# Gather indices kept on chip, an eight-slot ring, and the iota row in PSUM, in a message-passing kernel

## The diff under test

The ring of gathered rows gets eight slots in place of four. All 112 x 14 index columns are loaded once, in two transfers, and stay in SBUF for all phases; the reloads by SyncE and their waits are gone. GpSimd's loop over turns is written out in full: every batch of every phase has its own 14 gathers with constant addresses and constant waits. One pair of semaphores for each slot counts the gathers through all phases. The fp32 iota row that the one-hot comparisons read lies in a free part of a PSUM bank in place of SBUF.

```diff
-SLOTS = 4
+SLOTS = 8
+B_FIRST = 4
...
-def b_gathers(J, k, b, h):
+def b_gathers(ph, J, k, b, h):
 
     n = B_PART if h == 0 else BG - B_PART
     missing = BG - b_steps(b) if h == 1 else 0
-    return J * (16 * n * (K // SLOTS)) + 16 * (n * (k // SLOTS + 1) - missing)
+    earlier = ph * (BT * n - (BG - BGL if h == 1 and k == K - 1 else 0))
+    return J * (16 * n) + 16 * (earlier + n - missing)
...
-    src_idx = sb("src_idx", [P, SLOTS, BG], I32)
+    src_idx = sb("src_idx", [P, BNB * BG], I32)
     ring = sb("ring", [P, SLOTS, BG, D])
...
-    iota1 = sb("iota1", [P, P])
...
+    iota1 = ps_row[:, 2 * P:3 * P]
...
-        for s in range(SLOTS):
-            sp.dma_start(src_idx[:, s, :], src[:, s * BG:(s + 1) * BG]).then_inc(idx_loaded[s], 16)
+        for s, (k0, k1) in enumerate([(0, B_FIRST), (B_FIRST, BNB)]):
+            sp.dma_start(src_idx[:, k0 * BG:k1 * BG], src[:, k0 * BG:k1 * BG]).then_inc(idx_loaded[s], 16)
...
             def body(J, k, b):
-                s = k % SLOTS
-                if not (ph == 2 and isinstance(J, int) and J == BT - 1 and k >= K - SLOTS):
-
-                    for h in range(2):
-                        sp.wait_ge(gathered[ph][s][h], b_gathers(J, k, b, h))
-                        sp.sem_inc(load_begun, 1)
-                    ahead = k - (K - SLOTS) if is_int(J, BT - 1) and k >= K - SLOTS else b + SLOTS
-                    sp.dma_start(src_idx[:, s, :], src[:, bass.ds(ahead * BG, BG)]).then_inc(idx_loaded[s], 16)
...
-            def body(J, k, b):
-                s = k % SLOTS
-                pool.wait_ge(idx_loaded[s], J * (16 * (K // SLOTS)) + 16 * (ph * BNB // SLOTS + k // SLOTS + 1))
+            for b in range(BNB):
+                s = b % SLOTS
+                if ph == 0 and b in (0, B_FIRST):
+                    pool.wait_ge(idx_loaded[0 if b == 0 else 1], 16)
 
                 pool.wait_ge(extracted, b + (ph * BNB + 1))
-                pool.sem_inc(turn_begun, 1)
                 for g in range(b_steps(b)):
                     pool.indirect_dma_start(ring[:, s, g, :], None, table,
-                                            bass.IndirectOffsetOnAxis(src_idx[:, s, g:g + 1], 0)
-                                            ).then_inc(gathered[ph][s][g >= B_PART], 16)
-
-            turns(pool, body, lambda: None)
+                                            bass.IndirectOffsetOnAxis(src_idx[:, b * BG + g:b * BG + g + 1], 0)
+                                            ).then_inc(gathered[s][g >= B_PART], 16)
...
-        v.tensor_copy(iota1[:, :], iota_i[:, :])
+        v.tensor_copy(iota1, iota_i[:, :])
...
-                v.tensor_tensor(hot[:, q], iota1[:, :].unsqueeze(1).to_broadcast([P, BG, P]),
+                v.tensor_tensor(hot[:, q], iota1.unsqueeze(1).to_broadcast([P, BG, P]),
                                 end_rel[:, bass.ds(b, 1), :].rearrange("p b g -> p (b g)").unsqueeze(2)
                                 .to_broadcast([P, BG, P]), ALU.is_equal)
-                v.tensor_scalar(hot_head[:, q, :], iota1[:, :], head_rel[:, bass.ds(b, 1)], None, ALU.is_equal)
+                v.tensor_scalar(hot_head[:, q, :], iota1, head_rel[:, bass.ds(b, 1)], None, ALU.is_equal)
```

More of the change, by code:

```diff
@@ L918, in build_by_batch @@
     ps_t, ps_o, ps_ms = ps[0:2], ps[2:4], ps[0:4]
-    idx_loaded = [sem(f"b_idx_loaded{s}") for s in range(SLOTS)]
+    iota1 = ps_row[:, 2 * P:3 * P]
+    idx_loaded = sem2("b_idx_loaded")
     tables_loaded, weights_loaded = sem("b_tables_loaded"), sem("b_weights_loaded")
     ea_loaded = sem2("b_ea_loaded")
-    gathered = [[[sem(f"b_gathered{ph}_{s}_{h}") for h in range(2)] for s in range(SLOTS)] for ph in range(3)]
-    turn_begun, load_begun, store_begun = sem("b_turn_begun"), sem("b_load_begun"), sem("b_store_begun")
+    gathered = [[sem(f"b_gathered{s}_{h}") for h in range(2)] for s in range(SLOTS)]
+    store_begun = sem("b_store_begun")
     prep, consts_made, consts_set, spread, table_step = (sem("b_prep"), sem("b_consts_made"), sem("b_consts_set"),
@@ L1505, in body @@
                         h, g1 = (0, B_PART) if g == 0 else (1, b_steps(b))
-                        dve.wait_ge(gathered[ph][s][h], b_gathers(J, k, b, h))
+                        dve.wait_ge(gathered[s][h], b_gathers(ph, J, k, b, h))
                         if ph == 0:
```

## What the kernel has to compute

```python
def _L0_gnn_ref(x, edge_index, edge_attr, W1, b1, W2, b2, Ws, bs, Wn, bn):
    src, dst = (edge_index[0], edge_index[1])
    h = jax.nn.relu(edge_attr @ W1.T + b1)
    w = h @ W2.T + b2
    msg = w * x[src]
    agg = jax.ops.segment_sum(msg, dst, num_segments=x.shape[0])
    return jax.nn.relu(x @ Ws.T + bs + agg @ Wn.T + bn)

def _sage_pool_layer(x, src, dst, Wp, bp, Ws, Wn, b, n_nodes):
    m = jax.nn.relu(x @ Wp + bp)
    msgs = m[src]
    agg = jax.ops.segment_max(msgs, dst, num_segments=n_nodes)
    agg = jnp.where(jnp.isfinite(agg), agg, 0.0)
    return x @ Ws + agg @ Wn + b

x = _layernorm(x + _L0_gnn_ref(x, edge_index, edge_attr_17, ...))
h = _l2norm(jax.nn.relu(_sage_pool_layer(x, src, dst, Wp1, bp1, Ws1, Wn1, b1, n)))
h = _l2norm(_sage_pool_layer(h, src, dst, Wp2, bp2, Ws2, Wn2, b2, n))
x = _layernorm(x + h)
```

## The kernel as it stood

| | |
|---|---|
| time, median of 3 | 6457.54 us (6448.23 to 6462.13) |
| span of the profiled execution | 7536.7 us |
| GpSimd (POOL) busy | 4861.6 us (65%), x4697 |
| TensorE (PE) busy | 3691.8 us (49%); in the first 2600 us 1986.98 us |
| VectorE (DVE) busy | 2923.7 us (39%) |
| ScalarE (ACT) busy | 886.2 us (12%) |

### Its profile

How to read it: one execution, slowest core, us unless ns; L and a number is a source line. 1 busy time by engine, 2 the same in 40 slices (tenths; PEclk the granted TensorE clock), 3 DMA queues, 4 the chain that set the end, 5 groups by cost and what they waited for, 6 DMA issues and landing times.

```text
span 7536.7 us, 67188 instructions
## 1 busy us (share of the span) xinstructions
PE 3691.8 (49%) x17082; PEld 3115.9 (41%) x17082; DVE 2923.7 (39%) x7981; ACT 886.2 (12%) x2351; POOL 4861.6 (65%) x4697
## 2 busy tenths in 40 slices
PE   5777877778787842433333433442333233332333
PEld 3656666666665632333233423332222233222332
DVE  3334443444443433333333433342333343343344
ACT  1222222222222210000000000000000000000000
POOL 6666666666665557766667776657666767666665
PEclk7566666666666665565655655665555555655556
DMA  2222222222222211211222221211111212212121
GB/s 54 44 48 49 49 49 48 49 49 49 49 49 47 48 44 40 47 42 41 43 43 44 47 44 40 47 41 38 40 42 40 44 42 49 43 40 43 40 44 44
DMA packets 339477, 338.07 MB, mean 45 GB/s; under 512 B 239145, under 2 KB 241550, under 8 KB 339230
## 3 DMA queue, kind: packets, MB, share of 16 engines
q0 software_dynamic: 150048, 230.77, 15.3%
q1 hardware_dynamic: 189182, 105.01, 5.1%
HBM read 289.86 MB, written 45.56 MB: 45 GB/s over the span
## 4 chain that ended last, share of the span: by engine, by line
another core or an unknown queue 47%; PE 23%; issue 13%; DVE 9%; POOL 4%; ACT 3%; DVEq 0%; DMA 0%; SPq 0%; ACTq 0%; POOLq 0%
PE b_ps L1118 7%; PE b_ps L1111 7%; PE b_ps L1137 5%; DVE b_ring L1515 5%; POOL b_ring L1090 4%; PE b_ps L1150 1%; PE b_ps L1172 1%; PE b_ps L1160 1%; DVE b_node_new L1445 1%; DVE b_held L1409 1%; ACT b_held_in L1311 1%; PE b_ps L1162 0%; ACT b_w_sb L1300 0%; DVE b_bn L1436 0%
## 5 line engine op out<-in xcount | busy, mean ns | idle before, releaser
L1090 POOL DMA_INDIRECT b_ring<-b_m_tab,b_src_idx x3126 | 3225.5, 1032 | 1639.9 <-issue 991.9
L1090 POOL DMA_INDIRECT b_ring<-x_rows,b_src_idx x1563 | 1635.1, 1046 | 978.4 <-issue 522.2
L1137 PE MATMUL b_ps<-b_ring,b_hot 128*128 128x96 f32 x9378 | 1764.1, 374 | 186.5 <-DVE b_rows_out L1419 99.2
L1137 PEld LDWEIGHTS b_ps<-b_ring,b_hot 128*128 128x128 f32 x9378 | 1727.7, 288 | 227.0 <-DVE b_rows_out L1419 123.8
L1515 DVE SCALAR_TENSOR_TENSOR b_ring<-b_ring,b_keep_b 128x96 f32<-128x96 f32 x4353 | 1394.0, 320 | 629.7 <-issue 168.7
L1150 PE MATMUL b_ps<-b_held_in,b_hot_head 128*128 128x96 f32 x672 | 205.4, 399 | 1957.5 <-ACT b_held_in L1311 1361.8
L1150 PEld LDWEIGHTS b_ps<-b_held_in,b_hot_head 128*128 128x128 f32 x672 | 136.3, 253 | 2035.9 <-ACT b_held_in L1311 1419.9
L1118 PEld LDWEIGHTS b_ps<-b_w2a_sb,b_hT 97*128 97x128 f32 x3126 | 674.2, 307 | 410.8 <-ACT b_hT L1291 201.3
L1419 DVE TENSOR_TENSOR b_rows_out<-b_ps,b_head_add 128x96 f32<-128x96 f32 x336 | 85.5, 254 | 1901.0 <-ACT b_head_add L1315 1066.9
L1118 PE MATMUL b_ps<-b_w2a_sb,b_hT 97*128 97x96 f32 x3126 | 675.5, 394 | 131.3 <-ACT b_hT L1291 81.7
L1394 DVE TENSOR_TENSOR b_hot<-b_iota,b_end_rel 128x1792 f32<-128x1792 f32 x336 | 680.4, 2025 | 0.4 <-issue 0.2
(11 more groups left out here) (81 smaller groups left out, 2033.9 us busy)
## 6 DMA issues: line engine op xcount, KB each, us to landing
b_ring<-b_m_tab,b_src_idx POOLq DMA_INDIRECT x3126
b_ring<-x_rows,b_src_idx POOLq DMA_INDIRECT x1563
b_agg_tab<-b_rows_out SPq DMA_DIRECT2D x336, 48.0 KB
b_ea_sb<-b_ea SPq DMA_DIRECT2D x112, 136.0 KB
b_agg<-b_agg_tab SPq DMA_DIRECT2D x39, 336.0 KB
b_m_tab<-b_m_sb SPq DMA_DIRECT2D x26, 336.0 KB
b_self_tab<-b_self_out SPq DMA_DIRECT2D x26, 336.0 KB
b_self_in<-b_self_tab SPq DMA_DIRECT2D x26, 336.0 KB
```

The source lines that it names most:

```text
L1090: pool.indirect_dma_start(ring[:, s, g, :], None, table, bass.IndirectOffsetOnAxis(src_idx[:, s, g:g + 1], 0)).then_inc(gathered[ph][s][g ...
L1137: mm = nc.tensor.matmul(ps_agg[:, 0:D], hot[:, q, g, :], ring[:, s, g, :], start=g == 0, stop=g == b_steps(b) - 1)
```

## On the chip

New time over old: 0.9311, so faster.

The kernel with the change takes 6,010.93 us (median of 4, 6,008.28 to 6,019.83) against 6,454.45 us before: a ratio of 0.9311, 95% interval [0.9298, 0.9324]. In a later comparison on another chip it took 5,998.71 us (median of 5), a ratio of 0.9296 [0.9284, 0.9309].

What follows compares the result with a forecast made beforehand. GpSimd's one-after-another gathers were taken to bound the kernel. From the 6,457 us timed, the 434 us excess goes, leaving 6,023 us; with 40 us given back the forecast was 6,060 us, range 5,940 to 6,240 us.

Steps and rivals of the forecast that it cites:

- GpSimd bounds, at 0.94 + 0.30 us a gather: GpSimd issues the gathers one after another; 4,689 of them at 1.247 us need 5,847 us.
- The gather beside the comparison stands still: A gather starting inside VectorE's 2.03 us one-hot comparison, both inputs in SBUF, takes 2.56 us and ends only after it.
- The excess of 434 us: GpSimd's gather busy time, 4,861 us, over 4,426 us for undisturbed gathers; nearly all was expected to go.
- Floor, excess, phase boundaries, start and tail: Kernel before: 5,847 us of gathers, 434 us excess, 128.5 us at boundaries, some 60 us start and tail: about 6,470 us.
- The 507 and 466 us of slot waits: GpSimd's further waits for a free slot, said to belong mostly to the profiled execution; eight slots worth little of what is timed.
- 40 us given back: First phase turns bound by TensorE, 17.7 us a batch against 17.5 us for fourteen gathers; 40 us of gain lost.
- The fused steps of the scan: VectorE's scan steps, also with two SBUF inputs, were said to stretch no gather beside them.
- Written-out GpSimd code as the way to slower: Unrolled GpSimd program of 336 batches waits for instructions: 0.11 us more a gather, 516 us, about 6,540 us; chance of slower 0.04.

## Looking back

### Why the prediction was right

Predicted were 6,060 us with a range of 5,940 to 6,240 us; measured were 6,010.93 us, and 5,998.71 us in a second comparison. The cause is the comparison's second SBUF input. While VectorE ran the 2.02 us one-hot comparison with both inputs in SBUF, a gather that GpSimd started inside it ended only some 0.82 us behind it, up to 2.8 us after its own start in place of 0.94 us, and GpSimd's gathers are the chain that sets the end. With the iota row in PSUM alone, on the kernel before, the time fell from 6,454.7 to 6,001.7 us, all of the gain; with the row back in SBUF and the rest of the change kept, it was 6,485.9 us. In the kernel before, 334 of the 338 gathers that started inside a comparison took over 1.2 us; after the change none does.

- **GpSimd bounds, at 0.94 + 0.30 us a gather.** Right. After the change GpSimd waits for nothing but the 0.30 us between gathers and two phase boundaries of some 30 us.
- **The gather beside the comparison stands still because both inputs are in SBUF.** Right, and shown from both sides: with the comparison's other input in PSUM and the iota row in SBUF the kernel took 5,999.4 us. The Trainium skill, page "SBUF — State Buffer", section "Who interferes with whom", says that a VectorE instruction with two SBUF inputs contends with a GpSimd instruction that reads SBUF. The trace agrees: the gather, which reads its index column there, takes 2.59 us beside the first kind of comparison and 0.94 us beside the second.
- **The excess of 434 us, what the gathers take beyond 0.944 us each.** Too small. It came from the profiled execution of 7,536.7 us, in which GpSimd often waited for a slot. In a second profile of the same kernel, at 6,451.3 us, GpSimd is busy 4,924.9 us, 499 us above 4,689 x 0.944 = 4,426 us, and 464 us of it lie in the gathers that start inside a comparison; 440 to 455 us of the 499 went (busy time after: 4,485.3 and, in a second profile, 4,470.2 us). The time fell by 6,457.3 - 5,998.7 = 459 us on the same chip.
- **Floor, excess, phase boundaries, start and tail give 6,470 us for the kernel before, near the 6,457 us timed.** In part luck: two terms from the disturbed execution were off in opposite directions. The phase boundaries cost 59 us in the second profile and not 128.5 us, the excess is 499 us and not 434 us.
- **The 507 and 466 us of slot waits in the first profile are not the kernel's; eight slots are worth little.** Right. The second profile shows none, and with four slots and the rest of the change the kernel took 6,000.1 us.
- **40 us given back, since TensorE would bound the first phase with 17.7 us a batch against 17.5 us for fourteen gathers.** Wrong, and the larger part of the miss. The 17.7 us were read at a granted clock of 0.63 in the disturbed execution; in the second profile of the same kernel it was 0.77 over the first 2,000 us. After the change the clock was 0.78 in the first 2,000 us, which hold the whole first phase of gathers. TensorE was busy 1,643.9 of them for 8,546 matmuls, 14.7 us a batch (before: 1,987 us for 8,249), and GpSimd waited 0.3 us in all for a slot. The first phase's gathers were busy 27 us more than those of a later phase (1,513.0 us against half of 2,971.3), mostly for the next bullet's product and not for TensorE.
- **The fused steps of the scan, VectorE's fold of the 14 steps, stretch no gather.** Not quite. After the change 1,025 gathers started inside such a step (0.32 us each, two SBUF inputs) and lost 17 us together, 0.02 us each; 96 started inside the first phase's product of message and weight, and 54 of these lost 24 us together. That is most of the 59 us by which GpSimd's busy time is still above 4,426 us.
- **Written-out GpSimd code as the way to slower, at 0.11 us more a gather.** It did not happen, and no row showed the 0.11 us: the time between gathers is 1,428.5 us in sum after and 1,428.1 us in the second profile of before.

### What to carry to other kernels

Where GpSimd issues the DMAs that set the pace, look in the timeline for single DMA issues that last longer than the rest and ask which VectorE instruction they started in; a long instruction with two SBUF inputs is the suspect. Here moving either input to PSUM freed GpSimd (6,001.7 and 5,999.4 us); cutting the instruction into fourteen short ones with a wait behind each nearly did (6,066.7 us). Before sizing anything from a profile whose span is far above the timed executions, take a second profile: here 973 us of waits and a first phase at a granted clock of 0.63 in place of 0.77 were that execution's own. A change of several parts is worth taking apart: three of the four here (ring, indices, written-out loop), taken together without the PSUM row, gave nothing (6,485.9 us).

### What was not expected of the hardware

- The hold is not always one instruction long. With the comparison cut into 14 instructions without waits, which overlap (288 ns each, one every 0.21 us), 245 of the 678 gathers that started among them took over 1.2 us, each ending some 0.82 us behind the last piece, and the kernel took 6,295.6 us. With a wait behind each piece none of the 1,329 that started inside a piece took over 1.07 us and the kernel took 6,066.7 us, although VectorE then spent 5.94 in place of 2.92 us on them. That the overlap is what keeps GpSimd out is argued from these two runs, not seen in the trace, and why 433 of the 678 got through stays open.
- A gather is held only at its beginning. In the second profile of the kernel before, 334 of the 338 that started inside a comparison took over 1.2 us; the other four began within 0.03 us of its start. Of the 182 that were already running when a comparison began, one did, and it had started inside another long VectorE instruction. A held one ended 0.81 to 0.83 us after the comparison, wherever in it it had started.
- With the row in SBUF, eight slots were 0.5% slower than the kernel before (1.0049, [1.0032, 1.0066]) and four were not (1.0006, [0.9996, 1.0015]), measured on two chips. In the profiles the held gathers began 0.45 us into the comparison with eight slots and 0.50 us with four, and lost 483 and 468 us. Why the start moves stays open.
